# Row numbers in the empty places of sorted edge records (one core, four-layer graph network)

### Which function is being tuned?

```python
msg = x[src] * edge_weight[:, None]                          # layer 1: table row is 8*src + relation
sums = jax.ops.segment_sum(msg, edge_type * N + dst, num_segments=R * N)
agg = jax.ops.segment_sum(edge_vals[:, None] * x[edge_src], edge_dst, num_segments=N)    # layer 2
h_prime = jax.ops.segment_sum(e[:, None] * h[dst], src, num_segments=n)                  # layer 3
```

### What does the change do?

In the image of the empty list the word `R_IDX` of record (p, u) becomes 24 * p + (u mod 8) in place of 0, in both lists; in `rec_dst` the word `R_ROW` becomes eight times that. The numbers are at most 3055, within the 3125 nodes. GpSimd makes them with one iota for each list, ahead of its two others; VectorE waits for them (`pads_numbered`) and copies them in, three instructions in all.

```diff
+PADS = 8
+        padi = {b.words: sb(f"padi{b.words}", [128, b.units], I32) for b in sorts}
+        made_empty, iotad, pads_numbered = sem("made_empty"), sem("iotad"), sem("pads_numbered")
...
         def _(pool):
+            for b in sorts:
+                pool.iota(padi[b.words][:, :], pattern=[[0, b.units // PADS], [1, PADS]], base=0,
+                          channel_multiplier=N // 128).then_inc(pads_numbered, 1)
             pool.iota(gid[:, :], pattern=[[1, NU]], base=0, channel_multiplier=0,
...
             dve.drain()
+            dve.wait_ge(pads_numbered, len(sorts))
             for b in sorts:
                 dve.memset(empty[b.words][:, :, :].bitcast(F32)[:, :, b.loc], NOWHERE)
+                dve.tensor_copy(empty[b.words][:, :, R_IDX], padi[b.words][:, :])
                 if b.words == REC:
+                    dve.tensor_scalar(empty[REC][:, :, R_ROW], padi[REC][:, :], 8.0, None, ALU.mult)
                     dve.memset(empty[REC][:, :, R_KEY], N)
```

More of the change, by code:

```diff
@@ L288, in sort_stage @@
         sums = ctx.enter_context(nc.psum_tensor("sort_sums", [128, len(sorts), 2 * NT], F32))
-        made_empty, iotad = sem("made_empty"), sem("iotad")
+        padi = {b.words: sb(f"padi{b.words}", [128, b.units], I32) for b in sorts}
+        made_empty, iotad, pads_numbered = sem("made_empty"), sem("iotad"), sem("pads_numbered")
         scattered = [sem(f"scattered{k}") for k in range(BATCHES)]
```

### What does the profiler show before the change?

The page is one execution under the profiler, slowest core; times in us unless marked ns, Lnnn a source line. Parts: engine busy times, 40 slices in busy tenths (PEclk is TensorE's granted clock), DMA queues, the critical chain, the costliest instruction groups (busy, mean ns, idle before and its releaser), DMA issues. The chain is left out here.

```text
span 7077.1 us, 68012 instructions
## 1 busy us (share of the span) xinstructions
PE 4218.2 (60%) x17738; PEld 2957.9 (42%) x17738; DVE 3514.2 (50%) x8546; ACT 1880.9 (27%) x4929; POOL 2994.4 (42%) x3029
## 2 busy tenths in 40 slices
PE   0023467777777397376666591455444994577659
PEld 0001334444444375134444481334324884355436
DVE  6900478888888512535554204553244112555447
ACT  0000046666666121003343120000011221244321
POOL 0677023333333155116666361666601443366520
PEclk9985688888888698688877695777676997798879
DMA  1001023333334175133336231333612663233220
GB/s 39 3 15 26 12 75 98 101 98 97 97 99 89 47 212 168 67 142 89 91 91 85 69 96 50 96 92 93 86 18 66 188 190 113 80 89 88 78 43 19
DMA packets 361123, 600.60 MB, mean 85 GB/s; under 512 B 119026, under 2 KB 245091, under 8 KB 357371
## 3 DMA queue, kind: packets, MB, share of 16 engines
q0 software_dynamic: 162496, 359.47, 21.0%
q1 hardware_dynamic: 198256, 236.85, 10.3%
HBM read 517.26 MB, written 78.63 MB: 84 GB/s over the span
## 5 line engine op out<-in xcount | busy, mean ns | idle before, releaser
L1665 POOL DMA_INDIRECT g0e_got<-g_table,g0e_rc x496 | 475.3, 958 | 1072.2 <-DVEq L1825 729.0
L1418 POOL DMA_INDIRECT g1e_got<-g_table,g1e_rc x496 | 489.1, 986 | 526.2 <-DMA g1e_rc<-rec_dst 294.0
L1418 POOL DMA_INDIRECT g2e_got<-g_table,g2e_rc x496 | 479.3, 966 | 338.8 <-issue 140.4
L1418 POOL DMA_INDIRECT g3e_got<-g_table,g3e_rc x440 | 429.2, 975 | 361.9 <-issue 116.3
L1474 PE MATMUL g2e_pa<-g2e_got,g2e_placew 128*125 128x256 f32 x992 | 338.6, 503 | 380.5 <-DVEq L1576 259.3
L250 POOL DMA_INDIRECT rec_dst<-bydst_rc,bydst_sloti x391 | 398.6, 1019 | 300.6 <-DVEq L442 175.4
L2628 PE MATMUL f_p<-f_w2s,f_hid 128*128 128x256 f32 (+1 forms) x2176 | 498.9, 386 | 40.8 <-ACT f_hid L2648 28.2
L1753 PE MATMUL g0e_spread<-g0e_expanded,g0e_by_tile 128*125 128x512 bf16 x992 | 414.5, 507 | 180.4 <-ACT g0e_spaced L1702 144.5
L2617 PE MATMUL f_p<-f_xt,f_w1s 128*128 128x256 f32 (+1 forms) x2176 | 495.4, 385 | 18.8 <-issue 6.7
L1702 ACT ACTIVATE g0e_spaced<-g0e_spread 125x512 bf16<-125x512 f32 x992 | 499.4, 624 | 20.7 <-remote 6.8
L2648 ACT ACTIVATE f_hid<-f_p,f_b1s 128x256 f32<-128x256 f32 (+1 forms) x544 | 251.7, 472 | 854.7 <-PE f_p L2617 480.7
(11 more groups left out here) (656 smaller groups left out, 8236.5 us busy)
## 6 DMA issues: line engine op xcount, KB each, us to landing
f_w1s<-in_L_ffn_W SPq DMA_DIRECT2D x32, 1024.0 KB
f_w2s<-in_L_ffn_W SPq DMA_DIRECT2D x32, 1024.0 KB
g_table<-g1t_out SPq DMA_DIRECT2D x25, 1000.0 KB
f_w1s<-in_L_ffn_w SPq DMA_DIRECT2D x40, 512.0 KB
f_w2s<-in_L_ffn_w SPq DMA_DIRECT2D x40, 512.0 KB
f_results<-f_y SPq DMA_DIRECT2D x72, 256.0 KB
f_b2s<-in_L_ffn_b SPq DMA_DIRECT2D x80, 128.0 KB
f_rows<-XN SPq DMA_DIRECT2D x3, 3125.0 KB
```

The lines of the kernel that those rows point to most:

```text
L1418: pool.indirect_dma_start(got[:, g % GOTS, j, :], None, table, bass.IndirectOffsetOnAxis(rc[:, g * GT + j, idx:idx + 1], 0))\
L1665: pool.indirect_dma_start(got[:, s, j, :], None, table, bass.IndirectOffsetOnAxis(rc[:, sl, j, R_IDX:R_IDX + 1], 0)).then_inc(got_in[s], 16)
```

### How fast was the old version?

| | us |
|---|---|
| median of three timed runs | 6609.47 |
| the profiled execution: span from first to last instruction | 7077.1 |
| span less median | 467.6 |
| gathers of g1e, first to last issue | 3157.1 to 3877.4 |
| gathers of g2e | 4420.9 to 5126.7 |
| gathers of g3e | 6096.7 to 6793.8 |

### What was predicted before the run?

The prediction took the kernel as a chain of stages, no engine busy above 60%. Tails of 21 us (`g1e`) and 22 us (`g2e`), together 43, were taken as 40: 6609.5 - 40 = 6569.5, about 6570 us; range 6546 to 6606.

### Did it help?

Faster: a run takes 0.57% less time than it did.

After the change the median is 6570.9 us (four runs, 6564.6 to 6577.1), against 6608.7 us for the kernel before on the same chip: the ratio is 0.9943, with an interval of 0.9929 to 0.9957. That is 38 us less. The forecast was 6570.

What follows compares the result with a forecast made beforehand.

Steps and rivals of the forecast that it cites:

- The cause: Empty groups in `g1e`, `g2e`: fetching row 0 holds a DMA engine three times as long as a scattered row.
- The fixed price by bytes: Skill's DMA price for gathers: about 2 us plus bytes / 436 GB/s, whatever the addresses; by it the change gains nothing.
- Which end the timed runs are at: `g1e`, `g2e`, `g3e` loops: timed runs likely lack the profile's 333 us of POOL waiting, so about 40 us gained.
- Rival (a): Timed loops wait as in the profile, only the last group waits for a landing: 6600 us; chance 0.24.
- The reason given for it: POOL's waits in the edge loops come from recording events; a profiled span would gain only 9 us, to 7068.
- the upper end: `g1e` and `g2e` tails at POOL's pace: the backlog of 13 empty groups counts in full, together 43 us.
- The lower end: `g1e` and `g2e` tails as first profiled: only the last group waits, 3.5 and 5.8 us, sum 9.3 us.
- The terms: Backlog of 13 empty groups removed: 21 us in `g1e`, 22 us in `g2e`; 0 in `g3e`, bound -3 us.
- the 43: Full backlog of `g1e` and `g2e` together, 43 us, of which 40 were taken because POOL's issue is not gapless.
- Layer 0 and the sort stage: `g0e` gains 0; the sort stage's three instructions, 1.9 us, hide before VectorE's 25.19 us input wait, costing 0.
- Rival (b): Rows at equal distances, 192 KB in `g1e`, 24 KB in `g2e`, meet like row 0: slower, 6673 us; chance 0.08.
- Rival (c): The `g1e` and `g2e` tails are slow for another reason than row 0: 0 us gained, 6609; chance 0.06.

Runs made afterwards that it cites:

- row 1000: Kernel after the change, but all empty places carry the one shared row 1000: 6610.8 us, ratio 0.9996 to the kernel before.
- `rec_src` alone changed: Of the change only the word `R_IDX` of `rec_src`, which `g3e` alone reads: 6603.6 us, ratio 0.9995 to the kernel before.
- 24 * p alone: Kernel after the change without the term u mod 8, so every empty unit has row 24 * partition: 6571.7 us, ratio 0.9942 to the kernel before.
- 16 * p: Kernel after the change, but empty places carry row 16 * partition, without u mod 8: 6568.1 us, ratio 0.9936 to the kernel before.

### Why was the prediction right?

**The cause.** Right. Empty groups were slow because their fetches share a row: 77 to 80 GB/s for row 0 and 77 to 78 for row 1000, 104 to 106 for rows spread by partition, all at one pace of issue. The share foretold as near 0.3 at 90 GB/s is 0.35 to 0.37 at 104 to 105, as it is in groups in use (0.36 at 103 to 104 after the change), since the loops run faster than in the first profile. The fixed price by bytes fails as the prediction said. The Trainium skill, page "DMA: Bandwidth & Descriptors", section "Anatomy of one DMA — SWDGE (gpsimd) path", counts about 2 us and the bytes and has no term for the rows. The runs disagree: they differ by 38 us with the same bytes.

**Which end the timed runs are at.** Right, and it decided the size. The loops run at POOL's pace: 634 and 627 us for the gathers where the prediction worked out 620 without waits, and the first profile had 720 and 706. Rival (a) is out.

**The reason given for it** failed in part. The prediction held that "a profiled execution, which keeps such waits", would show 7068. Recording need not bring such waits: the second profile of before and that of after have spans of 6602.6 and 6562.9, each 1.7 us below its execution's own time. The first profile caught an unusual execution, and since it has no time of its own, it stays open whether that once the recording made it long or something else. What carried the choice of the upper end is the other argument, the 467.6 us between span and median. The lower end, 9.3 us, was never at work.

**The terms.** `g1e` was put at 21 and `g2e` at 22 us. The last landings moved by 19.6 and 22.3 us against the end of the last gather, the last additions by 21.3 and 22.1, so the backlog was sized well (6.6 and 6.7 us a group against 5.0 of issue). In `g1e` 1.8 us of the 21.3 are not backlog but TensorE's last matmuls, 3.75 us before and 1.96 after, at a granted clock of 0.50 (1.2 GHz, 3610.1 to 3613.9) and 1.00 (2.4 GHz, 3590.9 to 3592.9); ahead of them it had stood for 2.54 and 1.50 us. The next work moved by 16.7 and 19.2 only. The term that the prediction put at nothing is what ends next: POOL's closing drain, which before ended beside VectorE and now holds the stage by 4.6 and 2.9 us. The prediction took 3 us off the 43 for gaps in POOL's issue; POOL's span didn't change (634.8 and 634.9 us from the first gather to the end of the last in `g1e`). That 40 came out so near 38 is luck to this extent: the deduction stood for something that was not there, and some 7 us that the drain took back were not foreseen. `g3e` was put at 0 with a bound of 3; this pair of profiles has 4.1 from its first gather to the end. But its gathers take 611.8 us with row 1000 and 623.1 with `rec_src` alone changed, which is the wrong order for a gain by the rows, and that run is within 0.9986 to 1.0004: the 4.1 is spread between executions. With it the spans differ by 39.7, without it by some 36; the medians of the runs differ by 38.

**Layer 0 and the sort stage.** Right at 0. In layer 0's empty groups the DMA share falls from 0.47 to 0.34 at the same 98 GB/s, and no stage behind it moves: `g1e` begins at 2953.8 and 2954.1. In the sort stage the three instructions take 0.60 + 0.60 + 0.33 = 1.5 us for the 1.9 estimated, the wait for the inputs shrinks from 25.0 to 24.1, by 0.9 where about 2 was foretold, and ends at 67.1, as in the earlier trace rows:

```profile
30.45 1.65 POOL L313 IOTA sort_padi<- 128x496 int32 x2 [28.26 <-POOLq L3472]
```

```profile
39.44 0.60 DVE L350 COPY sort_empty<-sort_padi 128x496 int32<-128x496 int32 x1
39.89 0.60 DVE L352 TENSOR_SCALAR sort_empty<-sort_padi 128x496 int32<-128x496 int32 x1
...
42.62 0.33 DVE L350 COPY sort_empty<-sort_padi 128x440 int32<-128x440 int32 x1
67.06 0.36 DVE L360 CAST bydst_kf<-bydst_ki 128x391 f32<-128x391 int32 x1 [24.11 <-DMA bydst_wf<-in_edge_weight]
```

**Rival (b), the regular pitch,** is false for the change and half true as a mechanism. 128 rows at 16, 24, 128 or 192 KB do not meet. Eight rows at 8 KB do in `g1e`, at about the pace of one shared row (6.6 us a group in turn, 6.3 inside one gather). What the Trainium skill measured on row pitches of plain copies (page "DMA: Bandwidth & Descriptors", section "Latency and other measured facts": nearly free at 512 KiB, dear from 2 MiB) agrees with the first and says nothing of the second. Rival (c) is out with the share of 0.37.

### What carries over to other kernels?

Padding that still fetches should fetch spread addresses: give each lane a row of its own, and don't trust "different rows" alone, since eight rows 8 KB apart were about as slow as one in one of the two tables here. A backlog in a queue counts only where a stage ends, so look at the DMA share behind the last issue of a stage; its gain is then cut short by the next thing that is late, here the issuing engine's own drain. When a profiled execution is several per cent longer than the timed median, take a second one before working out terms from its waits; here the second one lacked them.

### What did the runs show that was not expected?

- Rows of 1 KB in turn from gather to gather: eight at 1, 2 or 4 KB from one another keep up with the 103 to 105 GB/s at which POOL issues; eight at 8 KB drain at 79 GB/s in one table and about 101 in the other. What part of the address decides is open.
- POOL's closing drain ends 9.2 us after its last gather where the last groups are empty and land in time (3589.0 to 3598.2 and 4716.9 to 4726.1), and 5.0 us after it where they are not issued (3522.4 to 3527.4). Both spread-row kernels, 24 * p alone and 16 * p, have the same 9.2 us in both stages. Why the empty ones leave more behind on POOL, with their data landed after 1.4 us, was not tried.
